# Expert results summed by TensorE with diagonal weights instead of by ScalarE and VectorE

**Trace summary.** How to read it: one execution, slowest core, us unless ns; L and a number is a source line. 1 busy time by engine, 2 the same in 40 slices (tenths; PEclk the granted TensorE clock), 3 DMA queues, 4 the chain that set the end, 5 groups by cost and what they waited for, 6 DMA issues and landing times. The chain is left out here.

```text
span 1072.2 us, 17159 instructions
## 1 busy us (share of the span) xinstructions
PE 838.4 (78%) x4909; PEld 481.2 (45%) x4909; DVE 786.8 (73%) x2008; ACT 557.7 (52%) x1273; POOL 402.9 (38%) x386
## 2 busy tenths in 40 slices
PE   4888889979899979899998878866108888888452
PEld 1333334434435435345444343545108877877110
DVE  4567689877698887798877977654816777766398
ACT  5464644744655744755763435432106555555386
POOL 0000000630012684303376024765726777777100
PEclk9899999989999989999998999856559999999697
DMA  6453122322112322221231011551213333332573
GB/s 211 141 162 113 60 99 79 96 64 79 60 62 87 100 84 67 77 101 60 77 83 42 4 37 28 134 160 41 83 32 94 105 103 102 105 100 88 168 214 104
DMA packets 97120, 99.36 MB, mean 93 GB/s; under 512 B 12857, under 2 KB 71362, under 8 KB 96898
## 3 DMA queue, kind: packets, MB, share of 16 engines
q1 hardware_dynamic: 81682, 70.22, 22.3%
q0 software_dynamic: 12480, 26.63, 7.8%
q10 hardware_dynamic: 2864, 1.39, 0.5%
HBM read 70.72 MB, written 27.48 MB: 92 GB/s over the span
## 5 line engine op out<-in xcount | busy, mean ns | idle before, releaser
L1242 DVE TENSOR_TENSOR best<-unit_ps,best 128x1024 f32<-128x1024 f32 x144 | 175.8, 1221 | 107.5 <-PE unit_ps L856 104.6
L1051 ACT ACTIVATE chain_ps<-chain_ps 128x512 f32<-128x512 f32 x288 | 163.4, 582 | 147.1 <-PE chain_ps L825 146.3
L723 POOL DMA_INDIRECT rows_in<-token_rows,slot x128 | 138.0, 1078 | 136.6 <-DVE slot L1444 100.0
L855 PE MATMUL unit_ps<-shared,parts 128*128 128x512 f16 x448 | 173.9, 388 | 8.6 <-DVE best L1242 5.7
L856 PE MATMUL unit_ps<-shared,parts 128*128 128x512 f16 x448 | 173.3, 387 | 0.0
L710 POOL DMA_INDIRECT heavy_got<-scaled_table,heavy_nbr x100 | 115.8, 1158 | 147.3 <-DVE heavy_nbr L1323 118.0
L1927 POOL DMA_INDIRECT chosen_rows<-o_sb,target x144 | 144.4, 1003 | 67.5 <-DVE o_sb L2034 34.0
L814 PE MATMUL chain_ps<-shared,parts 128*128 128x512 f16 x320 | 126.8, 396 | 10.7 <-ACT chain_ps L1051 9.6
L815 PE MATMUL chain_ps<-shared,parts 128*128 128x512 f16 x320 | 126.5, 395 | 0.0
L1992 ACT ACTIVATE hT<-h_ps,params_at 128x128 f32<-128x128 f32 x288 | 82.4, 369 | 71.8 <-PE h_ps L1953 71.8
L1006 ACT CAST shared<-rank_ps 128x512 f16<-128x512 f32 x120 | 70.9, 591 | 90.3 <-PE rank_ps L790 88.2
(11 more groups left out here) (183 smaller groups left out, 1319.6 us busy)
## 6 DMA issues: line engine op xcount, KB each, us to landing
adj_sb<-in_adj_t SPq DMA_DIRECT2D x31, 1024.0 KB, 5.3
x_in<-rows_in SPq DMA_DIRECT2D x144, 65.0 KB
got<-chosen_rows SPq DMA_DIRECT2D x31, 256.0 KB, 3.2
scaled_table<-n_next SPq DMA_DIRECT2D x8, 512.0 KB, 3.2
out<-y SPq DMA_DIRECT2D x16, 256.0 KB, 2.2
chosen_rows<-o_sb,target POOLq DMA_INDIRECT x144, 2.3
rows_in<-token_rows,slot POOLq DMA_INDIRECT x128, 2.4
shared<-in_L_ffn_w SPq DMA_DIRECT2D x1, 2048.0 KB, 10.1
```

The costliest lines, as they stand in the source:

```text
L723: pool.indirect_dma_start(out=rows_in, in_=m_all[:, q * GT + a, :], in_offset=None, out_offset=bass.IndirectOffsetOnAxis(ap=slot[:, q % SL ...
L855: t_.matmul(dst, parts[:, h, HI, run, :], m, start=(run == runs[0]), stop=False)
L1051: s_.activation(chain_ps[:, bank, :], chain_ps[:, bank, :], ACT.Relu).then_inc(relued, 1)
L1242: v.tensor_tensor(mine, unit_ps[n % 2][:], mine, ALU.max).then_inc(unit_used, 1)
```

**Old kernel.**

- time, median of 3 runs: 1070.74 us (1070.56 to 1071.88)
- the profiled execution's own time: 1074.33 us
- its span: 1072.2 us
- busy over the span: PE 78%, DVE 73%, ACT 52%, POOL 38%
- last POOL scatter of `experts` issued: 995.89 us
- first fetch of `results` issued: 1001.61 us
- granted PE clock, 994 to 1010 us: 0.50
- granted PE clock, 1012 to 1022 us: 1.00
- PE busy, 1020 to 1040 us (clock 1.00): 11.33 us, 24 records, two to a matmul
- VectorE's first weighted add / statistics in `results`: 1009.16 / 1010.32 us
- DMA share, 1008 to 1012 us / 1040 to 1060 us: 1.05 to 1.07 / 0.48

**Task.**

```python
topk_vals, topk_idx = jax.lax.top_k(gate_logits, K)          # K = 2 of E = 16
topk_w = jax.nn.softmax(topk_vals, axis=-1)
h = jax.nn.relu(jnp.einsum('bsh,ehf->bsef', x, w1) + b1)
expert_out = jnp.einsum('bsef,efh->bseh', h, w2) + b2
sel = jnp.take_along_axis(expert_out, topk_idx[:, :, :, None], axis=2)
moe = jnp.sum(topk_w[..., None] * sel, axis=2)
y = x + moe
mu = jnp.mean(y, axis=-1, keepdims=True)
var = jnp.var(y, axis=-1, keepdims=True)
return (y - mu) / jnp.sqrt(var + EPS) * gamma + beta          # FFN of the normalised x
x = x + _L0_ffn_ref(_layernorm(x, axis=-1), ...)              # x: 8 x 1024 x 128
```

**Modification.** The weights become diagonal matrices: 64 for the first choice, made by ScalarE, one in each of the first 64 steps of `experts`; 64 for the second choice, made by VectorE ahead of its loop in `results`. TensorE sums three terms in PSUM: the identity times `m_all` as before, and for each tile two 128-column float32 matmuls of a diagonal with a fetched row tile. ScalarE's weighting and VectorE's weighted add go. Statistics and normalisation read PSUM, in six banks instead of three, and only the normalised rows are written to `y`.

```diff
+SUMS = 6
+        first_diagonals = sb("first_diagonals", [P, TILES, P])
+        second_diagonals = shared[:, 0:2 * TILES * P].bitcast(F32).rearrange("p (t i) -> p t i", t=TILES)
...
 def experts(...):
+            def first_diagonal(t):
+                s.activation(first_diagonals[:, t, :], ident, ACT.Copy, scale=weight_all[:, 0, t:t + 1])
+
             for k in range(MOE_STEPS + 1):
                 if k < MOE_STEPS:
                     keep_x(k)
+                if k < TILES:
+                    first_diagonal(k)
                 if k >= 1:
                     relu(k - 1)
...
 def results(...):
-        partial = sb("partial", [P, 3, GT, C])
-        sum_ps = [ctx.enter_context(nc.psum_tensor(f"sum_ps{k}", [P, GT, C], F32)) for k in range(3)]
+        sum_ps = [ctx.enter_context(nc.psum_tensor(f"sum_ps{k}", [P, GT, C], F32)) for k in range(SUMS)]
...
         def _(pe):
             t = nc.tensor
             for i in range(GROUPS):
-                dst = sum_ps[i % 3][:]
-                if i >= 3:
-                    pe.wait_ge(y_ready, i - 2)
-                t.matmul(dst, ident, m_all[:, group_tiles(i), 0:C], start=True, stop=False)
-                pe.wait_ge(first_ready, i + 1)
-                t.matmul(dst, ident, partial[:, i % 3, :, :], start=False,
-                         stop=True).then_inc(partial_ready, 1)
+                dst = sum_ps[i % SUMS]
+                if i >= SUMS:
+                    pe.wait_ge(z_ready, i - SUMS + 1)
+                t.matmul(dst[:], ident, m_all[:, group_tiles(i), 0:C], start=True, stop=False)
+                pe.wait_ge(fetched[i % FETCHES], 16 * 2 * (i // FETCHES + 1))
+                pe.wait_ge(diagonals_made, i + 1)
+                for a in range(GT):
+                    tile = i * GT + a
+                    t.matmul(dst[:, a, :], first_diagonals[:, tile, :], got[:, i % FETCHES, 0, a, :], start=False,
+                             stop=False)
+                    ins = t.matmul(dst[:, a, :], second_diagonals[:, tile, :], got[:, i % FETCHES, 1, a, :],
+                                   start=False, stop=(a == GT - 1))
+                ins.then_inc(y_ready, 1)
...
-            def weigh_first(i):
-                ...
-                for a in range(GT):
-                    ins = s.activation(partial[:, i % 3, a, :], got[:, i % FETCHES, 0, a, :], ACT.Copy,
-                                       scale=weight_all[:, 0, i * GT + a:i * GT + a + 1])
             def normalize(i):
                 act.wait_ge(scales_ready, i + 1)
+                if i >= Y_RING:
+                    act.wait_ge(out_stored[i % Y_RING], 16 * (i // Y_RING))
                 for a in range(GT):
-                    ins = s.activation(y[:, i % Y_RING, a, :], y[:, i % Y_RING, a, :], ACT.Identity,
+                    ins = s.activation(y[:, i % Y_RING, a, :], sum_ps[i % SUMS][:, a, :], ACT.Identity,
                                        scale=rs[:, i % 2, a:a + 1], bias=shift[:, i % 2, a:a + 1])
...
-            def add_second(i):
-                ...
+            def make_diagonals(i):
+                for tile in range(i * GT, (i + 1) * GT):
+                    ins = v.tensor_scalar(second_diagonals[:, tile, :], ident, weight_all[:, 1, tile:tile + 1], None,
+                                          ALU.mult)
+                ins.then_inc(diagonals_made, 1)
             def statistics(i):
                 dve.wait_ge(y_ready, i + 1)
...
-                    ins = v.bn_stats(st[:, a, :], y[:, i % Y_RING, a, :])
+                    ins = v.bn_stats(st[:, a, :], sum_ps[i % SUMS][:, a, :])
...
+            for i in range(GROUPS):
+                make_diagonals(i)
             dve.wait_ge(gamma_in, 16)
             for k in range(GROUPS + 2):
                 if k < GROUPS:
-                    add_second(k)
+                    statistics(k)
                 if 1 <= k < GROUPS + 1:
                     invert(k - 1)
-                if k < GROUPS:
-                    statistics(k)
-                if 1 <= k < GROUPS + 1:
                     scales(k - 1)
```

More of the change, by code:

```diff
@@ L205, in build @@
                      past_semaphores, gap, run, grid, nobody, weight_all, tile_row, tile_expert, rows_in, eps)
-        experts(nc, nowhere, params, beta_sb, x_sb, const, tile_row, tile_expert, rows_in, chosen_rows)
-        results(nc, gamma, const, out, x_sb, m_all, weight_all, chosen_rows, eps)
+        first_diagonals = sb("first_diagonals", [P, TILES, P])
+        second_diagonals = shared[:, 0:2 * TILES * P].bitcast(F32).rearrange("p (t i) -> p t i", t=TILES)
+        experts(nc, nowhere, params, beta_sb, x_sb, const, weight_all, first_diagonals, tile_row, tile_expert, rows_in,
+                chosen_rows)
+        results(nc, gamma, const, out, x_sb, m_all, weight_all, first_diagonals, second_diagonals, chosen_rows, eps)
     return nc
@@ L1862, in _, with experts @@
                            weight_all, tile_row, tile_expert)
-def experts(nc, nowhere, params, beta_sb, x_sb, const, tile_row, tile_expert, rows_in, chosen_rows):
+def experts(nc, nowhere, params, beta_sb, x_sb, const, weight_all, first_diagonals, tile_row, tile_expert, rows_in,
+            chosen_rows):
     with ExitStack() as ctx:
@@ L2051, in _, with results @@
                     add_bias(k - 2)
-def results(nc, gamma, const, out, x_sb, m_all, weight_all, chosen_rows, eps):
+def results(nc, gamma, const, out, x_sb, m_all, weight_all, first_diagonals, second_diagonals, chosen_rows, eps):
     with ExitStack() as ctx:
@@ L2072, in results @@
         shift = sb("shift", [P, 2, GT])
-        sum_ps = [ctx.enter_context(nc.psum_tensor(f"sum_ps{k}", [P, GT, C], F32)) for k in range(3)]
+        sum_ps = [ctx.enter_context(nc.psum_tensor(f"sum_ps{k}", [P, GT, C], F32)) for k in range(SUMS)]
         gamma_in = sem("gamma_in")
         fetched = [sem(f"fetched{k}") for k in range(FETCHES)]
-        first_ready = sem("first_ready")
-        partial_ready = sem("partial_ready")
+        diagonals_made = sem("second_diagonals_made")
         y_ready = sem("y_ready")
@@ L2135, in _ @@
             s = nc.scalar
-            def weigh_first(i):
-                if i >= 3:
-                    act.wait_ge(partial_ready, i - 2)
-                act.wait_ge(fetched[i % FETCHES], 16 * 2 * (i // FETCHES + 1))
-                for a in range(GT):
-                    ins = s.activation(partial[:, i % 3, a, :], got[:, i % FETCHES, 0, a, :], ACT.Copy,
-                                       scale=weight_all[:, 0, i * GT + a:i * GT + a + 1])
-                ins.then_inc(first_ready, 1)
             def deviation(i):
@@ L2160, in _ @@
             act.dma_start(gamma_sb[:], gamma.partition_broadcast(P)).then_inc(gamma_in, 16)
-            weigh_first(0)
-            weigh_first(1)
             for k in range(GROUPS + 1):
-                if k + 2 < GROUPS:
-                    weigh_first(k + 2)
                 if k < GROUPS:
@@ L2238, in _ @@
                     times_gamma(k - 2)
-                if k >= 2:
                     add_x(k - 2)
```

**Outcome.** Change in run time: -1.1%.

The changed kernel takes 1060.01 us (median of 4 runs, 1056.63 to 1063.52), against 1071.31 us for the kernel before in all runs beside it (1070.56 to 1073.14, 4 runs). The ratio is 0.9892, 95% interval 0.9857 to 0.9927: 11.3 us faster by the medians. The forecast was 1064.2 us, 1059 to 1069.

A forecast was written before the change was run, and what follows sets the result against it. VectorE paces the results stage at 3.66 us a group, then TensorE at 3.1: 16 x (3.66 - 3.1) = 9 us gained, some 2.5 back. Forecast 1064.2 us, 1059 to 1069; faster 0.83, same 0.09, slower 0.08.

The forecast's parts named there:

- who paced the stage before: Results stage, last 70 us: VectorE sets the pace, its weighted add starting every 3.66 us, once for each of 16 groups.
- the term that goes: VectorE's weighted add in the results stage, 1.12 of 3.66 us a group; about 2.5 us left, perhaps 2.75.
- TensorE becomes the pace, at 3.1 us a group: Results stage: one identity matmul, about 0.95 us, plus eight diagonal matmuls make TensorE the pace; 9 us gained over 16 groups.
- the diagonal matmul: TensorE, results stage: eight 128-column matmuls a group, sixteen records at 0.13 us each, 2.1 to 2.2 us.
- VectorE's diagonals end where it began anyway: 64 second diagonals ahead of VectorE's results loop, estimated at 0.15 us each, end near 1011 us, where VectorE began anyway.
- the half clock: TensorE's first group of the results stage runs at half clock after an idle start, giving back some 2.5 us, an estimate.
- ScalarE's diagonals cost nothing: Expert stage: 0.386 us a step fits 0.95 us idle, counted as nothing; if fully delaying TensorE, 25 us and 1089 us.

**Why the prediction was right, and where it was not.**

**The main cause.** The kernel became faster because VectorE, which paces the results stage before and after, lost its weighted add: its group fell from 3.66 to 2.70 us, and the time from the first to the last statistics from 53.1 to 38.4 us. With that add alone put back, the period was 3.73 us and the kernel took 1076.6 us, slower than the 1071.8 us of the kernel before in the same comparison. Of the 14.7 us that the loop gained, 3.9 went back, because VectorE makes its 64 diagonals first and begins its statistics 12.6 us after the stage's first fetch issue, not 8.7. The net is the 11.0 us by which the stage is shorter (the stretch after the last statistics gave the remaining 0.1); the medians differ by 11.3 us.

**Right: who paced the stage before, and the term that goes.** The prediction read a VectorE group of 3.66 us with 1.12 us of add in it, and allowed 2.5 to 2.75 us for what is left, the upper end for slower statistics from PSUM. It is 2.70, but not for that reason: the statistics took 14.2 us for 64 instructions from PSUM, against 13.9 from SBUF before:

```profile
L2191 DVE BATCH_NORM_STATS2 st<-y 128x6 f32<-128x128 f32 x64 | 13.9, 281 | 0.0
```

Two other things did it. The add was worth 1.03 us of period, not 1.12: with it put back the period rose from 2.70 to 3.73 us, and before the change the next instruction started 1.03 us after the add (1055.00 and 1056.03). And 0.07 us came back through the new order of VectorE's loop. Its timeline, from one turn before the change and one after (start us, us):

```profile
1056.03 0.17 DVE L2207 RECIPROCAL rs<-sd 128x4 f32<-128x4 f32 x1
1056.15 0.87 DVE L2191 BATCH_NORM_STATS2 st<-y 128x6 f32<-128x128 f32 x4
1056.94 0.14 DVE L2211 SCALAR_TENSOR_TENSOR shift<-mv,rs 128x4 f32<-128x4 f32 x1
1057.06 0.38 DVE L2200 BATCH_NORM_AGGREGATE mv<-st 128x2 f32<-128x6 f32 x4
```

```profile
1046.08 0.88 DVE L2189 BATCH_NORM_STATS2 st<-sum_ps 128x6 f32<-128x128 f32 x4
1046.88 0.16 DVE L2205 RECIPROCAL rs<-sd 128x4 f32<-128x4 f32 x1
1047.07 0.16 DVE L2209 SCALAR_TENSOR_TENSOR shift<-mv,rs 128x4 f32<-128x4 f32 x1
1047.18 0.38 DVE L2198 BATCH_NORM_AGGREGATE mv<-st 128x2 f32<-128x6 f32 x4
```

The shift needs the reciprocal. Before, the statistics stood between the two; now the shift follows at once and starts 0.19 us after the reciprocal, where the statistics started after 0.12. Up to the aggregate the three take 1.10 us instead of 1.03. By as much the period with the add put back exceeds that of before, 3.73 against 3.66 us. No run changed the order alone.

**Wrong: that TensorE becomes the pace, at 3.1 us a group.** This step sized the gain at 16 x (3.66 - 3.1) = 9 us. TensorE's group measured 2.65 us. The mis-sized term was the diagonal matmul: 0.13 us a record, two records a matmul, 2.1 to 2.2 us for eight, was taken from the expert stage, where such matmuls stand in short runs of four, eight records, of 1.06 us each:

```profile
985.33 1.06 PE L1963 MATMUL o_ps<-params_at,hT 128*128 128x128 f32 x8
```

In the changed kernel's unbroken row a diagonal matmul is 0.39 us long in the profile, but the next one starts 0.22 us after it, so eight take 1.78 us, and the identity matmul 0.87 us instead of 0.95. A run of four ends with a full 0.39 us, and 3 x 0.22 + 0.39 is the 1.06 us (0.223 unrounded): the price held the end of each run, which in a row the next matmul overlaps. With TensorE at 2.65 us, VectorE at 2.70 stays the pace. With the identity matmul left out, TensorE's busy time fell from 18.0 to 14.1 us in 18 us of the loop, and the loop stayed at 38.4 us.

**Wrong: that VectorE's diagonals end where it began anyway.** They were estimated at 0.15 us each, for which the prediction named no row, with an end near 1011 us in the trace of before, 9.4 us after the fetch issue; the first statistics stood at 8.7 us there. They measured 12.62 / 64 = 0.197 us, and the first sum waited 4.8 us for VectorE: the last matmul of group 0 ended at 1005.54 us, the first statistics began at 1010.37. Without VectorE's diagonals the first statistics came 4.7 us earlier after the fetch issue, the last 2.3 us.

The Trainium skill, page "VectorE: DVE Perf Modes", section "The TRN2 errata", gives for a VectorE instruction from SBUF 58 cycles plus the elements over the mode's factor at 0.96 GHz. It adds that this is too low for a single instruction, with a measured fixed term of about 150 cycles. Estimates from the two for 128 float32 elements at two a cycle are (58 + 64) / 0.96 = 127 ns and (150 + 64) / 0.96 = 223 ns; the trace has 197 ns for each of 64 in a row, and the measurement decides. The same section's 120 cycles from PSUM would make each statistics instruction 65 ns longer, an estimate; the trace has 14.2 against 13.9 us for 64, which is 5 ns, and the measurement decides here too.

**Half right: the half clock.** The prediction took off 2.5 us because the first group runs at the half clock. It did run so: between 1002 and 1006 us the granted clock was 0.50, the lower of its two levels, and between 1006 and 1008 it was 0.96 in the mean. But VectorE was still making diagonals then, so the slow group did not reach the end. With VectorE's diagonals left out VectorE did wait: 1.73 us for the second sum, whose first matmul still ran in part at the half clock (1.53 us long, against 1.02 at the full clock), and 1.19 us for the third.

**The sum, and luck.** The forecast sum was 9 - 2.5 = 6.5 us; the stage gave 14.73 - 3.89 + 0.12 (a shorter tail) = 10.96 us. The gain of the loop was undersized by 5.7 us, and what went back by 1.4 us and put down to the wrong cause. The two errors offset each other in part, and the range reached 5 us below the forecast, so the median of 1060.01 us lay inside it, 1 us from its lower end; one of the four runs, 1056.63 us, lay outside. The direction followed from the right reading of the stage before. That the size came inside the range was in part luck.

**Right: ScalarE's diagonals cost nothing.** The prediction read 0.95 us of ScalarE's idle time a step before its ReLUs, and 0.386 us for one diagonal, which measured 0.40 us. With the diagonals left out the expert stage measured 188.6 us, with them 188.1.

**How the profile could mislead.** Two views pointed at TensorE: its busy time was 18.00 of 18 us against VectorE's 17.55, and the chain of waits ran along TensorE until 1024.43 us. The sum that VectorE takes up at 1024.46 us is that of group 6, though, the seventh statistics; TensorE had begun group 7 at 1021.61 us. What ended at 1024.43 was the next group's sum, so that the chain named the wrong sum as the release. The reliable signs were the 0.2 us of idle time before the statistics, and the 3.2 us by which TensorE's last sum, at 1045.58 us, was ahead of the last statistics, at 1048.78. The Trainium skill, page "Perfetto Trace Analysis", section "Identifying the Most-Contended Engine", warns that TensorE's matmul busy share is not a good measure of how near it is to its limit. It did not tell the pace in this trace either: the 18.00 us shrank to 14.10 without moving the loop. The section looks at the busy share of the weight loads instead; that was 14.65 of 18 us here, below VectorE's 17.55.

**What to carry to other kernels.**

When work leaves the engine that paces a loop, size both sides by the loop's period, and take the receiving engine's price from an unbroken row of the same instruction: short runs with waits between them overstated a matmul here by a fifth. Two engines can end within 2% of each other (2.70 and 2.65 us a group), and then a full busy share and the chain of waits can point at the wrong one, as here; idle time before the consumer tells. Preparation placed ahead of a pacing engine's loop is paid in its late start as far as no other engine would have held up the loop: 2.3 of 12.6 us here.

**What the runs showed of the hardware that was not expected.**

VectorE's statistics of a 128x128 float32 tile cost nearly the same from PSUM as from SBUF (14.2 and 13.9 us for 64). ScalarE's normalisation was cheaper from PSUM, 23.7 us for 64 against 26.0 before, when it read `y` in SBUF and wrote it in place:

```profile
L2155 ACT ACTIVATE y<-y,shift,rs 128x128 f32<-128x128 f32 x64 | 26.0, 478 | 0.0
```

That is 370 against 406 ns each. The Trainium skill's page "VectorE: DVE Perf Modes", section "The TRN2 errata", has ScalarE at 172 cycles plus the elements from PSUM and 224 from SBUF at 1.2 GHz, by which an estimate of the difference is 43 ns. The trace is near it, with 36 ns.
